# Taking the branch for missed edges ahead of the landed scatters, and making the router columns at the end of the edge phase

### Which function is being tuned?

```
xn = layernorm(x)
# edges: gather, weight, and add up by source node
new_x = segment_sum(edge_weight[:, None] * xn[dst], src)
out1 = tanh(batchnorm(new_x @ hamilton1))       # hamilton: quaternion matrix of a weight
gnn = out1 @ hamilton2
mix = mixer(xn)                                 # linear attention and a small MLP
x = x + gnn + mix
logits = layernorm(x) @ Wr + br                 # router, 8 experts, top 2
out = x + experts(layernorm(x), top2(softmax(logits)))
```

### What does the change do?

- The wait for the landed scatters (`s_put`) is taken from ahead of the block and put inside the condition (`first_landed`), and in front of SyncE's loads in the node phase.
- The loads of the first two pairs ahead of the block are gone, and with them their repetition inside the condition; all loads are issued in the node phase.
- The transpositions and products for the router columns, and VectorE's two copies, move from the start of the node phase to the end of the edge phase. The transposed matrix now goes to `kvs` (was: the end of `out1T`).

```diff
-SUM_EARLY = 2
...
@@ tensor_edges
             for _ in mixer:
                 pass
+            e.wait_ge(s_ham, 1)
+            e.wait_ge(s_mfin, NT)
+            for j in range(KC):
+                for q in range(KC):
+                    k = e.transpose(bank[7][:, j * D + q * P:j * D + (q + 1) * P], Hm[1][:, q, j * P:(j + 1) * P], ident)
+            k.then_inc(s_rp, 1)
+            e.wait_ge(s_rv, KC + 3)
+            for q in range(KC):
+                for j in range(KC):
+                    k = e.matmul(bank[6][:, q * NX:(q + 1) * NX], kvs[:, j, q * P:(q + 1) * P], Wr[:, j, :],
+                                 start=(j == 0), stop=(j == KC - 1))
+            k.then_inc(s_rp, 1)
@@ vector_edges
             k.then_inc(s_ham, 1)
+            e.wait_ge(s_rp, 3)
+            e.tensor_copy(kvs, bank[7].rearrange("p (a b) -> p a b", a=KC)).then_inc(s_rv, 1)
+            e.wait_ge(s_rp, 4)
+            e.tensor_copy(Hm[1][:, :, D:DE], bank[6][:, 0:KC * NX].rearrange("p (a b) -> p a b", a=KC)).then_inc(s_rv, 1)
@@ ahead of the block
         for e in (nc.sync, nc.scalar, nc.gpsimd, nc.vector, nc.tensor):
-            for i in range(N_ACC):
-                e.wait_ge(s_put[i], 16 * puts[i])
             e.wait_ge(s_sum, (ET - T0) // 2)
             e.wait_ge(s_tables, 3)
             e.wait_ge(s_dT, PRODUCTS)
...
-        for u in range(SUM_EARLY):
-            load_sums(nc.sync, u, s_accl[u])
...
+        def first_landed(e):
+            for i in range(N_ACC):
+                e.wait_ge(s_put[i], 16 * puts[i])
@@ the block, on every engine
                 with if_missed(e):
+                    first_landed(e)
...
@@ sync_nodes
-            for u in range(SUM_EARLY, pairs):
+            first_landed(e)
+            for u in range(pairs):
                 if u >= SUM_RING:
                     e.wait_ge(s_accp, in_pair(u - SUM_RING)[-1] + 1)
                 load_sums(e, u, s_accl[u % SUM_RING])
```

More of the change, by code:

```diff
@@ L1312, in gps_layer @@
             e.wait_ge(s_dT, PRODUCTS)
-        second_table, second_loads = sem("second_table"), sem("second_loads")
+        second_table = sem("second_table")
         s_accl = [sem(f"accl{i}") for i in range(SUM_RING)]
@@ L1317, in gps_layer @@
         accs = work(SUM_RING * N_ACC, 2 * D).rearrange("p (u i) d -> p u i d", i=N_ACC)
-        assert SUM_EARLY * N_ACC * 2 * D <= KEYS_WORDS + 6 * 16
         def load_sums(e, u, done):
@@ L1404, in _ @@
                                         ALU.is_equal, ALU.mult).then_inc(s_select, 1)
-                    e.wait_ge(second_loads, 16 * N_ACC * SUM_EARLY)
             @block.scalar
@@ L1445, in _ @@
                         wait_added(e, t)
[L1446 to L1449, removed]
         turned.again()
@@ L1565, in first_product @@
                     k.then_inc(s_o1p, 1)
[L1567 to L1577, removed]
             for u in range(pairs):
@@ L1630, in turned_sums @@
                                     ALU.add).then_inc(s_newT, 1)
[L1632 to L1635, removed]
             measured = 0
```

### Where does the old version spend its time?

The page is one execution under the profiler, slowest core; times in us unless marked ns, Lnnn a source line. Parts: engine busy times, 40 slices in busy tenths (PEclk is TensorE's granted clock), DMA queues, the critical chain, the costliest instruction groups (busy, mean ns, idle before and its releaser), DMA issues. The chain is left out here.

```text
span 2134.4 us, 36016 instructions
## 1 busy us (share of the span) xinstructions
PE 1787.9 (84%) x10577; PEld 1517.3 (71%) x10577; DVE 1567.5 (73%) x5078; ACT 1107.7 (52%) x2215; POOL 1229.2 (58%) x799
## 2 busy tenths in 40 slices
PE   3989899788788788877988628826999999999998
PEld 3956577566666566655766514615999999999998
DVE  5667577787887877784433129797888888888887
ACT  2634354222224242323322202847999889999987
POOL 1357788788887887787777840001445444444443
PEclk7589999898889999988999859966999999999999
DMA  9868877777778797879888777352888888888885
GB/s 314 297 152 157 153 104 103 123 116 107 113 107 173 113 182 119 164 100 190 167 158 156 112 166 240 107 195 89 231 234 233 235 229 242 233 233 239 232 238 145
DMA packets 324270, 373.53 MB, mean 175 GB/s; under 512 B 36518, under 2 KB 284025, under 8 KB 324063
## 3 DMA queue, kind: packets, MB, share of 16 engines
q1 hardware_dynamic: 193660, 235.27, 36.2%
q0 software_dynamic: 101664, 101.02, 34.8%
q10 hardware_dynamic: 28738, 34.82, 5.4%
HBM read 225.25 MB, written 146.72 MB: 174 GB/s over the span
## 5 line engine op out<-in xcount | busy, mean ns | idle before, releaser
L1220 POOL DMA_INDIRECT acc_dram<-third x566 | 901.4, 1593 | 258.4 <-issue 139.5
L2184 POOL DMA_INDIRECT out<-node,small x105 | 175.6, 1673 | 335.2 <-DVE node L2114 251.7
L606 PE MATMUL bank<-work,third 128*128 128x256 f32 x1132 | 304.8, 412 | 42.4 <-ACT third L1174 42.3
L2037 PE MATMUL bank<-up_parts 128*128 128x256 f32 (+1 forms) x2688 | 331.5, 283 | 2.9 <-DVE up_parts L2068 2.9
L2037 PEld LDWEIGHTS bank<-up_parts 128*128 128x128 f32 x2688 | 326.0, 193 | 4.5 <-DVE up_parts L2068 4.5
L1174 ACT ACTIVATE third<-bank 128x512 f32<-128x512 f32 x283 | 168.3, 597 | 288.7 <-DMA acc_dram<-third 230.9
L2050 PE MATMUL bank<-down_parts 128*128 128x256 f32 x2520 | 315.4, 284 | 0.0
L2050 PEld LDWEIGHTS bank<-down_parts 128*128 128x128 f32 x2520 | 305.3, 191 | 0.0
L606 PEld LDWEIGHTS bank<-work,third 128*128 128x128 f32 x1132 | 223.0, 210 | 82.6 <-ACT third L1174 43.6
L1164 ACT ACTIVATE third<-bank 128x512 f32<-128x512 f32 (+1 forms) x142 | 84.7, 597 | 319.1 <-PE bank L595 312.9
L524 PE MATMUL bank<-turned 128*128 128x245 f32 (+2 forms) x432 | 144.1, 436 | 88.7 <-DVE turned L868 84.4
(11 more groups left out here) (302 smaller groups left out, 2905.1 us busy)
## 6 DMA issues: line engine op xcount, KB each, us to landing
turned<-in_w_up SPq DMA_DIRECT2D x56, 1024.0 KB
turned<-in_w_down SPq DMA_DIRECT2D x56, 1024.0 KB
acc_dram<-fixed SPq DMA_DIRECT2D x15, 1280.0 KB, 10.3
work<-xn_dram SPq DMA_DIRECT2D x146, 128.0 KB, 3.3
work<-acc_dram SPq DMA_DIRECT2D x72, 256.0 KB, 4.4
work<-src_dram SPq DMA_DIRECT2D x141, 128.0 KB, 3.9
at_dram<-turned ACTq DMA_DIRECT2D x48, 256.0 KB, 3.9
work<-at_dram ACTq DMA_DIRECT2D x24, 512.0 KB, 4.6
```

The costliest lines, as they stand in the source:

```text
L606: k = e.matmul(bank[3 + h][:, (u - t) * D:(u - t + 1) * D], B[:, u % (2 * QUAD), :], win[:, q % 3, :], start=True, stop=True)
L1220: e.indirect_dma_start(acc_dram[i], bass.IndirectOffsetOnAxis(put_i[:, t:t + 1], 0), M[:, t % (ROW_QUADS * QUAD), :], None, compute_op=ALU ...
L2037: k = e.matmul(ps, W1s[:, 2 * b + wp, q, h * P:(h + 1) * P], xTs[:, 2 * b + xp, q, 0:w], start=(q == 0 and (wp, xp) == TERMS[0]), stop=(q ...
L2184: e.indirect_dma_start(out, bass.IndirectOffsetOnAxis(slot_i[:, n:n + 1], 0), yb[:, i % 2, c, :], None, bounds_check=N - 1, oob_is_err=Fal ...
```

### How fast was the old version?

| what | before |
|---|---|
| time, median of 3 runs | 2132.79 us (2127.04 to 2133.72) |
| profiled execution, its own time | 2135.69 us |
| its span | 2134.4 us |
| granted clock of TensorE, mean (of full speed) | 0.905 |
| PE busy | 1787.9 us (84%) |
| DVE busy | 1567.5 us (73%) |
| POOL busy | 1229.2 us (58%) |
| ACT busy | 1107.7 us (52%) |

### Did it help?

The kernel needs nearly the same time, 0.32% less.

| what | before | after |
|---|---|---|
| time, median of 20 runs each | 2134.07 us (2125.65 to 2140.32) | 2126.74 us (2121.84 to 2135.52) |
| ratio | | 0.9968, 95% interval [0.9956, 0.9981] |
| profiled execution, its own time | 2135.69 us | 2122.43 us |
| its span | 2134.4 us | 2121.2 us |
| granted clock, mean | 0.905 | 0.909 |

A forecast was written before the change was run, and what follows sets the result against it. VectorE's sums were taken to bound what follows the gap between edge and node phase. Likely 1.9 us saved less about 1, at best 7 less 1.5, weighed to 2.5 us off 2132.8: 2130.3 us, range 2123 to 2135.5.

The forecast's parts named there:

- VectorE's first sum bounds the start of the node phase: Between edge and node phase: branch about 7.8 us after the landing, then router columns 4.0 us, before VectorE's sums.
- four engines would take their branch beneath the scatters: At the block: all engines but GpSimd branch while scatters run, so their part of the 7.8 us branch is hidden.
- GpSimd can't: At the block: GpSimd issues scatters until 1254.2 us; with its branch, engines are free at about 1262.0, at best near 1256.4.
- the first sum 4 to 5 us behind the meeting: Start of node phase: loads now start at the meeting, putting the first sum at about 1266.3 us, at best 1261.
- all 4.0 us of the columns go: Router columns move to where the quaternion matrix is ready, about 1238.1 us, 16 us before GpSimd ends, saving 4.0 us.
- 1 to 1.5 us for pairs that wait for loads: First pairs of the node phase: a pair takes 2.5 us at 314 GB/s, costing some 1 to 1.5 us.
- The likely case of 1.9 less 1 us: Between edge and node phase: first sum at about 1266.3 us, 1.9 us saved, less about 1 us for slower pairs.
- the weighing to 2.5 us: Whole kernel: likely and best case weighed to 2.5 us saved, off 2132.8 us.
- the best case: Between edge and node phase: engines free near 1256.4 us, first sum at 1261, 7 us saved less 1.5.
- The rival: Node phase: VectorE starved for ten pairs, not three; about 5 us lost against 2 saved, 2136 us; slower by over 0.3%: 0.07.

### Why was the prediction right in its direction and too small in its size?

The main cause of the measured 0.32%, as far as the traces show it, is that all five engines now read the condition and jump while the last scatters run. They leave the block 2.9 us after the end of the last scatter's issue on GpSimd, from which all times here are counted, and not 9.8 us. With this alone (the router columns left at the start of the node phase) VectorE's first sum came at 8.21 us, against 13.95 us before and 7.82 us with the whole change, and TensorE's first product started 3.34 us earlier than before, of 3.60 us with the whole change. With the columns alone moved, 0.33 us were left at that product. Without the block at all the first sum came at 7.08 us, so 0.7 us are all that is left to win from it there.

- The prediction said that VectorE's first sum bounds the start of the node phase and that it waits for the branch and then the router columns. This held: 9.8 us to the release and 4.0 us of columns, against a first sum at 13.95 us.
- It said that four engines would take their branch beneath the scatters. They did: their drains at the end of the block come 9.6 to 16.5 us ahead of the end of the last scatter's issue (1229.2 to 1236.1 against 1245.66 us).
- It said that GpSimd can't, because it issues scatters until the end, and would reach the meeting of all engines at the end of the block up to 7.8 us after the last issue, at about 1262 us in the trace of before, at best near 1256.4 us. This is the step that failed. GpSimd's sequencer runs ahead of the scatters it has handed on: it read the condition 3.1 us before the end of its last scatter's issue and jumped beneath it. Only its drain of 2.39 us (the row that ends the block on each engine) and the semaphores stay, and the release came 2.9 us behind the last scatter, which would have been 1257.1 us in the trace of before. With the wait for the landed scatters put back on GpSimd alone, so that it could not run ahead, the release went to 8.6 us.
- It put the first sum 4 to 5 us behind the meeting, by the issue and the landing of three loads; its own terms (three issues of 0.47 us, 2.7 to 4.7 us to landing) add up to 4.1 to 6.1 us. It came 4.9 us behind it (1248.6 to 1253.48).
- It said that all 4.0 us of the columns go. They do leave the path, but they are not a saving of their own: moved alone they gave 3.45 us at the first sum and 0.33 us at the first product, because the third pair of node tiles had been on its way while they ran; put back into the changed kernel they cost 0.39 us at the first sum, beneath the first loads.
- It charged 1 to 1.5 us for pairs that wait for loads. This was too little: VectorE waited 3.0 us for them, 2.25 us of it ahead of the first product, and between the first sum and the first product 2.5 us of the 6.13 us were given back. That the net at the tanh is 1.28 us (4.85 us won) and looks like the charge is luck: the first eight matmuls of that product took 4.69 us after the change and 5.92 us before, as the clock's rise from 1.2 to 2.4 GHz fell earlier within them (granted clock 0.77 and 0.61). In eight executions this group took 4.7 to 6.2 us, and no edit accounts for which.
- The likely case of 1.9 less 1 us took the upper end for GpSimd's branch, and the weighing to 2.5 us stayed near it. The release came 4.9 us earlier than assumed (1257.1 against 1262.0), and the traces came near the best case instead, 7 less 1.5 us: 4.85 us at the tanh, of which 3.60 us are shown to be the change's and 1.23 us are that group.

The whole time fell by 6.8 us, 4.1 to 9.4 us by its interval, a gain of over 0.3% that the prediction held for unlikely (0.22). What exceeds the traced microseconds is not told apart from the spread of the runs, which moved the end of the last scatter by up to 15.6 us between profiled executions; its cause stays open.

The rival, that loads which all start late starve VectorE for ten pairs, did not come about: it waited ahead of five later pairs, 3.0 us in all. It has a true core, though: with the six loads that SyncE had issued ahead of the block moved behind it, and with the branch still behind the landing, the first product started 4.07 us later than before.

### What carries over to other kernels?

A block under a condition that is not entered still costs its branch: here 1.0 us to read and compare, 2.4 to 4.9 us by engine and execution until the next instruction runs, and 2.4 us for GpSimd's drain at the end. Put it where every engine can take it beneath other work, and put the waits for data inside the condition and at the first true use; one engine that still waits ahead of it brings most of the cost back (GpSimd alone: the release at 8.6 us, against 2.9 us with none and 9.8 us with all five). Two savings next to each other on one path need not add up: look at what the second one hides (here the landing of the loads) before both are counted.

### What did the runs show that was not expected?

- GpSimd's sequencer ran ahead of its indirect DMAs: it read the condition at 1242.6 us, while the scatter issued at 1242.25 us was running and that of 1244.11 us was still to come. In all three kernels in which it branched without waiting for the scatters it read the condition 3.1 us before the end of the last one's issue.
- The drain of GpSimd at the end of the block takes 2.39 us in all seven profiles that have the block, whether it begins 0.4 us or 7.8 us behind the last scatter's issue; those of the other engines take 0.05 to 0.08 us in the changed kernel.
- The jump took GpSimd 4.0, 4.2 and 4.6 us where all five engines jumped within a few us of each other, and 2.7 to 3.0 us in the four kernels where it jumped alone. The Trainium skill, Advanced Engine Details and Errata, section Control Flow Timing, has a compare-and-branch at about 108 ns. The rows show 45 to 63 ns for the instruction on four engines and 3.8 to 4.7 us on TensorE, whose row lasts until its next one begins; the measurement decides. The gap behind the branch, not the branch, is the price here.
- From the end of the first group of the first product to the table load for the tanh it was 58.3 to 58.4 us in all eight executions, so in these kernels what was won or lost by the end of that group was still there at the tanh.
